# A scan stage with its time-step product of x on two other engines, and its output weights scaled in four groups

## The chip, the cores and the metric

The kernel runs on the 8 cores of one Trainium2 chip, with no exchange between them: each core computes 512 tokens of one of four sequences of 1024. The metric is the device time in microseconds of the slowest core, the median over several runs.

## The reference

A layer: x + SSM(LayerNorm(x)) + FFN(LayerNorm(x)), in float32. The change touches the SSM part, which for 32 heads of 64 channels, 8 groups with 32 states each, is

```python
zxbcdt = (xn @ W_in + b_in) * mup_vector          # z, xBC, dt
x, B, C = split(silu(causal_conv(xBC)))           # 2048, 256, 256 columns
dt = softplus(dt + dt_bias);  a = exp(dt * -exp(A_log))
state[t] = a[t] * state[t - 1] + (dt[t] * x[t]) outer B[t]
y[t] = state[t] @ C[t] + D * x[t]
y = groupnorm(y * silu(z)) * norm_w               # 8 groups of 256 columns
out = y @ W_out + b_out
```

The FFN is a shared expert beside 8 routed ones with a softmax top 2.

## The kernel before

A first part (to about 200 us) prepares high and low half-precision parts of the weights, computes the state that a core's tokens begin with, the convolution's channels and the experts. The second part is the scan over the core's 512 tokens in Q = 4 chunks q of 128 tokens, in each of which G = 8 groups g are worked off; the step number is s = 8q + g, from 0 to 31. Steps are taken in pairs, one even and one odd. The third part multiplies the gate z (its second half of blocks), squares, and multiplies by the output weights (`times_w_out`, line 994).

Every engine has its own program, written out by hand in the same order, and engines wait for one another by semaphores alone; an instruction that waits holds everything behind it on its engine. For each step:

- TensorE (PE) makes the decay exponents (`diff`, lines 805 and 806, two steps ahead), at every odd step the share of the carried state (`carried`, line 843) and of the tokens within the chunk (`within`, line 854) for the pair. At g = 3 it makes the chunk's new state (`states`, line 830).
- ScalarE (ACT) takes the exponentials (`decays`, line 1194; `decay`, line 1182).
- VectorE (DVE) multiplies them with C times B (`weigh`, line 1740), adds D times x to the result (`take_y`, line 1751), updates the state (`new_states`, lines 1727 and 1729), and makes low halves of the gate's weights (`split_low`, line 1452, after steps 9, 11, 13 and 15).
- GpSimd (POOL) sets rows of C apart (`own_rows`, line 1365), spreads the state (`spread`, line 1322, 128 x 1024) and scales C (`scale_c`, line 1373). Of these, `carried` of the next chunk's steps waits for `spread` and `scale_c`.

The operand of `within` and `states` is `xd`, the chunk's x with tokens on partitions, times the time step dt. For the next chunk, q + 1, TensorE turns x in four pieces r of four 128 x 128 transposes (`x_tokens`, line 815), at g = 3 (r = 0 and 1), 5 (r = 2) and 7 (r = 3), into a PSUM bank, and VectorE multiplies from the bank by dt into `xd` (`steps_x`, line 1660).

PSUM has two banks for sums, three "a" banks that ScalarE empties and three "d" banks that VectorE empties. The functions `ring_a` and `ring_d` write down the order of the items in each. An item of an a bank waits until the third item before it has been emptied (`a_slot`); an item of a d bank waits for the item that was in its bank before (`d_slot`). `("xt", q, r)` is the item of the transposes.

The output weights `wo` (16 blocks of 128 x 256) arrive by one DMA and are scaled by `norm_w` in place, all 16 in a row after step 15 (`OUT_NORM_AT`), line 1809. TensorE waits for this (`s_normed`) ahead of `times_w_out`.

Of the kernel before, what the change touches and what calls it, by code (L numbers as in the profile page):

```python
# [17 lines left out]
ALU = mybir.AluOpType  # L18
# [131 lines left out]
def ring_a():  # L150

    out = [("xn", 0, c) for c in range(KC)]
    for what, p in MAIN:
        if what == "tokens":
            out += [("xn", p, c) for c in range(KC)]
        if what == "feed":
            out += ["pc"] * (p == NPREV // 2 - 1) + [("pu", n) for n in pair(p, NPREV)]
        if what == "turn":
            out += [("pxt", n) for n in pair(p, NPREV) if n >= NB]
        if what == "own":  # L160
            out += [("u", n) for n in pair(p, NCONV)]
        if what == "experts":
            out.append(("gate", p))
    out += [("E", 0, 0), ("diff", 0), ("diff", 1)]
    for s in range(Q * G):
        q, g = divmod(s, G)
        if s + 2 < Q * G:
            out.append(("diff", s + 2))
        if s in Z_AT:
            out.append(("z", Z_AT[s]))  # L170
        if g == 1:
            out.append(("E", q, 1))
        if q + 1 < Q and g == 5:
            out.append(("E", q + 1, 0))
    return out + [("z", n) for n in range(Z_AHEAD, NX)]


def ring_d():


    out = []
    for what, p in MAIN:
        out += {"small": ["small"], "gram": [("gram", p)], "spread": [("spread", p)], "tail": ["ptail"],
                "sums": ["sums"], "cum": ["cum"]}.get(what, [])
        if what == "two banks":
            few_from = len(out)
        if what == "three banks":
            few_to = len(out)
        if what == "experts":
            out += [("up", p)] + ["comb"] * (p == 0) + [("bc", p)]  # L190
            out += {NF - 2: [("xt", 0, 0), ("xt", 0, 1)], NF - 1: [("xt", 0, 2), ("xt", 0, 3)]}.get(p, [])
    for s in range(Q * G):
        q, g = divmod(s, G)
        if s % 2 == 0:
            out += [("y", s), ("y", s + 1)]
            continue
        if s == 1:
            out.append(("bt", 0))
        if s == Z_GRAM_AT:
            out.append(("gram", WZ))  # L200
        if s == Z_SCALE_AT:
            out.append(("spread", WZ))
        if s in TOTAL_AT:
            out.append(("ot", TOTAL_AT[s]))
        if q + 1 < Q:
            if g == STATES_AT:
                out.append(("st", q))
            out += [("xt", q + 1, r) for r in X_AT.get(g, [])]
        if q + 2 < Q and g == 5:
            out.append(("bt", q + 1))  # L210
    out += [("wo", g, k) for g in range(G) for k in range(2)]
    return out, few_from, few_to
# [14 lines left out]
def layer_program(nc, x, w_x, w_z, w_small, w_gu, w_out, w_down, par, rows, constf, constb, picks, heads, c_rows, out):  # L227
    ctx = ExitStack()
    with ctx:
# [274 lines left out]
        s_crow = sem("s_crow")  # L504
        s_crep = [sem(f"s_crep{b}") for b in range(2)]
        s_cm = Signal(sem("s_cm"), HALVES)
        s_cs = Signal(sem("s_cs"), HALVES)
        s_g = Signal(sem("s_g"), HALVES)
        s_m = Signal(sem("s_m"), list(range(Q * G)))
# [82 lines left out]
        def _(pe):  # L592
# [215 lines left out]
                last.then_inc(a_full.sem, 1)  # L808

            def x_tokens(q, r):  # L810
                b = d_slot(("xt", q, r))
                if q == 0:
                    pe.wait_ge(s_silu.sem, s_silu.at(max(CONV_ORDER.index(4 * r + k) for k in range(4))))
                for k in range(4):
                    last = nc.tensor.transpose(b[:, span(k)], xbc[:, 4 * r + k, span(q)], ident)  # L815
                last.then_inc(d_full.sem, 1)

            def b_tokens(q):
                b = d_slot(("bt", q))
# [4 lines left out]
            def states(q):  # L824

                b = d_slot(("st", q))
                pe.wait_ge(d_done.sem, d_done.at(("xt", q, 3)))
                for g in range(G):
                    for h in range(4):
                        last = mm(b[S * h:S * (h + 1), g * HP:(g + 1) * HP], bp[:, g, h, :],  # L830
                                  xd[:, (4 * g + h) * HP:(4 * g + h + 1) * HP], start=True, stop=True,
                                  skip_group_check=True)
                last.then_inc(d_full.sem, 1)
# [11 lines left out]

            def within(s):

                g = s % G
                b = d_bank[d_bank_of[("y", s)]]
                pe.wait_ge(s_m.sem, s_m.at(s))  # L850
                for pr in range(2):
                    for e in range(2):
                        h = 2 * pr + e
                        last = mm(b[HP * e:HP * (e + 1), span(pr)], xd[:, (4 * g + h) * HP:(4 * g + h + 1) * HP],  # L854
                                  mb[s % 4][:, span(h)], start=False, stop=True, skip_group_check=True)
                last.then_inc(d_full.sem, 1)
# [141 lines left out]
            for n in range(Z_AHEAD, NX):  # L998
# [2 lines left out]
                if n == Z_AHEAD + 7:  # L1001
                    turn_sums(0)
                gate_input(n)
            pe.wait_ge(s_normed, 1)
            for g in range(G):
                for k in range(2):
                    times_w_out(g, k)
# [5 lines left out]
        def _(act):  # L1013
# [203 lines left out]
            for s in range(Q * G):  # L1217
                q, g = divmod(s, G)
                if s + 2 < Q * G:
                    decays(s + 2)  # L1220
                if s in Z_AT:
                    take_gate(Z_AT[s])
                if s == GATES_AT:
                    for n in range(Z_AHEAD):
                        gate(n)
                if g == 1:
                    decay(q, 1)
                if q + 1 < Q and g == 5:
                    decay(q + 1, 0)
                if s == Z_SPLIT_AT[0]:  # L1230
                    act.wait_ge(s_ffn.sem, s_ffn.at(KC - 1))
                    scale_known(WZ)
                if s in Z_SPLIT_AT:
                    split_high(WZ, Z_SPLIT_AT.index(s), False)
# [17 lines left out]
        def _(pool):  # L1252
# [115 lines left out]
            def scale_c(q, b):  # L1368
# [4 lines left out]
                gp.tensor_tensor(v, v, eb[:, 4 * b:4 * b + 4, :], ALU.mult).then_inc(s_cs.sem, 1)  # L1373
                pool.wait_ge(s_cs.sem, s_cs.at((q, b)))

            own_rows(0, 0)
            own_rows(0, 1)
            scale_c(0, 0)
# [2 lines left out]
            for q in range(Q - 1):  # L1381
                own_rows(q + 1, 1)
                spread(q, 0)
                scale_c(q + 1, 0)
                if q == 0:
                    largest(WZ)
                spread(q, 1)
                scale_c(q + 1, 1)
                if q + 2 < Q:
                    own_rows(q + 2, 0)  # L1390
# [14 lines left out]
        def _(dve):  # L1405
# [381 lines left out]
            for s in range(Q * G):  # L1787
# [15 lines left out]
                for i, at in enumerate(Z_SPLIT_AT):  # L1803
                    if s == (at + 1) // 2 * 2 + 1:
                        split_low(WZ, i, s_lo_z)
                if s == OUT_NORM_AT:
                    dve.wait_ge(s_raw_out, 16)
                    for n in range(NX):
                        ins = v.tensor_scalar(wo[:, n, :], wo[:, n, :], norm_w[:, n:n + 1], None, ALU.mult)  # L1809
                    ins.then_inc(s_normed, 1)  # L1810
                if s in TOTAL_AT:
# [1 line left out]
                if q + 1 < Q:  # L1813
                    if g == STATES_AT:
                        new_states(q)
                    for r in X_AT.get(g, []):
                        steps_x(q + 1, r)
                    if q + 2 < Q and g == 5:
                        decayed_b(q + 1)

# [103 lines left out]
```

## Time and profile before

| what | value |
|---|---|
| median of 3 runs | 340.26 us (339.83 to 340.31) |
| profiled execution, its own time | 341.13 us |
| its span, slowest core (core 1) | 339.3 us |
| spans of the eight cores | 334.1 to 339.3 us |
| busy share on core 1: PE, DVE, ACT, POOL | 89%, 75%, 59%, 30% |
| chain of work that ended last: PE, DVE, DMA | 69%, 15%, 7% |

The page gives the busy time of each engine, the chain followed back from the last instruction, and groups of instructions with what ended the idle time before them. The span lies 1.8 us under the execution's own time, and that execution 0.9 us over the median of the runs. Everything below is read on core 1.

### The profile page before, as it was taken

How to read it: one execution, taken by the hardware profiler on the slowest of the kernel's cores; microseconds unless marked ns; L12 is line 12 of the kernel's file. 1: busy time of each engine (PE TensorE's matmuls, PEld its weight loads, DVE VectorE, ACT ScalarE, POOL GpSimd, SP SyncE). 2: the span in 40 equal slices, each digit the busy share in tenths (PEclk: the TensorE clock that was granted, in tenths of full speed). 3: DMA queues.
4: the chain of work that ended last, by engine and by line, in shares of the span. 5: the costliest groups of instructions: out<-in, count | busy, mean ns of one | idle time of the engine just before them, and what ended most of it. 6: DMA issues, size and time to landing. Idle time of an engine off the chain costs nothing.

```text
span 339.3 us, 6306 instructions; the slowest of 8 cores (334.1 to 339.3 us)
## 1 busy us (share of the span) xinstructions
PE 302.3 (89%) x2423; PEld 194.0 (57%) x2423; DVE 255.7 (75%) x479; ACT 200.7 (59%) x375; POOL 102.8 (30%) x109
## 2 busy tenths in 40 slices
PE   0748987489899999999999899997979999999996
PEld 0715744126455555444444459996957887456884
DVE  3069798987997677889998848879999554964443
ACT  1268073468989989785957355377562577961000
POOL 2130210232523464173314153235532130630300
PEclk9969897959999999989989999999997999998989
DMA  7998400000000000010000282138001010000001
GB/s 205 314 338 270 190 2 0 0 0 3 0 2 1 2 3 1 17 47 0 2 1 0 54 238 85 32 56 257 18 15 33 3 33 0 2 1 0 2 0 62
DMA packets 8157, 19.41 MB, mean 57 GB/s; under 512 B 1024, under 2 KB 5728, under 8 KB 7232
## 3 DMA queue, kind: packets, MB, share of 16 engines
q1 hardware_dynamic: 8128, 19.01, 18.2%
q8 instruction: 19, 0.31, 0.4%
q14 instruction: 10, 0.08, 0.1%
HBM read 17.96 MB, written 1.05 MB: 56 GB/s over the span
## 4 chain that ended last, share of the span: by engine, by line
PE 69%; DVE 15%; DMA 7%; issue 3%; ACT 3%; SPq 2%; POOL 1%; DVEq 0%; ACTq 0%; POOLq 0%
PE bank L610 11%; PE bank L611 10%; PE bank L612 10%; PE bank L994 9%; DMA xbc<-w_gu 7%; PE bank L854 4%; PE bank L843 4%; PE bank L660 3%; DVE late L1552 2%; PE bank L698 2%; PE bank L815 2%; PE bank L797 2%; DVE gu_l L1809 2%; PE bank L805 2%; PE bank L806 2%
## 5 line engine op out<-in xcount | busy, mean ns | idle before, releaser
L1552 DVE SCALAR_TENSOR_TENSOR arena<-arena,parm 128x512 f32<-128x512 f32 x45 | 34.8, 819 | 5.1 <-ACT arena L1053 4.3
L1052 ACT ACTIVATE arena<-bank,ev_bias,ev_scale 128x512 f32<-128x512 f32 x29 | 22.8, 786 | 21.8 <-PE bank L612 14.4
L610 PE MATMUL bank<-xh,gu_h 128*128 128x512 f16 (+1 forms) x68 | 27.5, 405 | 5.1 <-DVE arena L1649 5.0
L1194 ACT ACTIVATE late<-bank,da 128x128 f32<-128x128 f32 x64 | 17.6, 379 | 23.1 <-PE bank L806 23.1
L1552 DVE SCALAR_TENSOR_TENSOR late<-arena,parm,late 128x512 f32<-128x512 f32 x42 | 30.2, 767 | 1.0 <-ACT late L1053 1.0
L994 PE MATMUL bank<-gu_l,xbc 128*128 128x256 f32 x128 | 30.8, 404 | 0.0
L994 PEld LDWEIGHTS bank<-gu_l,xbc 128*128 128x128 f32 x128 | 25.8, 203 | 4.9 <-issue 0.8
L611 PE MATMUL bank<-xl,gu_h 128*128 128x512 f16 (+1 forms) x68 | 27.7, 407 | 0.0
L612 PE MATMUL bank<-xh,gu_l 128*128 128x512 f16 (+1 forms) x68 | 27.7, 407 | 0.0
L1751 DVE SCALAR_TENSOR_TENSOR xbc<-xbc,parm,bank 128x128 f32<-128x128 f32 x64 | 19.2, 341 | 9.9 <-PE bank L854 9.4
L1782 DVE SCALAR_TENSOR_TENSOR wd_l<-bank,gv,wd_l 128x256 f32<-128x256 f32 x32 | 14.0, 480 | 16.2 <-PE bank L994 15.4
L1313 POOL TENSOR_TENSOR arena<-arena 128x512 f16<-128x512 f32 (+1 forms) x9 | 12.3, 1374 | 34.4 <-ACT arena L1116 25.6
L843 PE MATMUL bank<-arena 128*128 128x128 f32 x128 | 19.0, 291 | 3.5 <-DVE arena L1660 2.4
L610 PE MATMUL bank<-late,wx_h 128*128 128x512 f16 (+1 forms) x40 | 16.6, 423 | 5.6 <-DVE wx_l L1452 4.9
L1322 POOL TENSOR_TENSOR arena<-sc,cf 128x1024 f32<-128x1024 f32 x8 | 15.1, 1893 | 20.3 <-DVE sc L1729 15.6
L1552 DVE SCALAR_TENSOR_TENSOR late<-late,parm 128x512 f32<-128x512 f32 x27 | 21.1, 780 | 0.0
L1194 ACT ACTIVATE arena<-bank,da 128x128 f32<-128x128 f32 x64 | 17.7, 385 | 4.1 <-PE bank L806 4.1
L660 PE MATMUL bank<-xbc 128*128 128x128 bf16 (+1 forms) x110 | 10.1, 250 | 11.1 <-DMA xbc<-w_x 9.8
L1649 DVE SCALAR_TENSOR_TENSOR arena<-bank,in_scale,arena 128x512 f32<-128x512 f32 (+1 forms) x17 | 12.7, 745 | 9.4 <-PE bank L612 6.4
L843 PEld LDWEIGHTS bank<-arena 128*128 128x128 f32 x128 | 16.6, 197 | 5.1 <-DVE arena L1660 2.9
L1053 ACT ACTIVATE late<-bank,late 128x512 f32<-128x512 f32 x23 | 18.2, 790 | 0.0
L1137 ACT ACTIVATE arena<-bank,down_s 128x512 f32<-128x512 f32 (+1 forms) x17 | 11.8, 692 | 9.0 <-PE bank L612 8.9
(259 smaller groups left out, 802.1 us busy)
## 6 DMA issues: line engine op xcount, KB each, us to landing
xbc<-w_x SPq DMA_DIRECT2D x4, 640.0 KB, 9.8
xbc<-w_down SPq DMA_DIRECT2D x1, 2176.0 KB, 8.8
arena<-c_rows SPq DMA_DIRECT2D x32, 64.0 KB, 2.4
gu_h<-w_z SPq DMA_DIRECT2D x1, 2048.0 KB, 11.2
gu_l<-w_out SPq DMA_DIRECT2D x1, 2048.0 KB, 11.8
xbc<-w_gu SPq DMA_DIRECT2D x1, 1152.0 KB, 23.1
arena<-x SPq DMA_DIRECT2D x2, 512.0 KB, 8.0
xbc<-w_gu SPq DMA_DIRECT2D x1, 1024.0 KB, 14.3
```

Of the source, the lines that this page charges most:

```text
L610: mm(o, wh, rh, start=start, stop=False)
L611: mm(o, wh, rl, start=False, stop=False)
L612: return mm(o, wl, rh, start=False, stop=stop)
L660: last = mm(b[0:m, 0:m], w, w, start=i == 0 and k == 0, stop=i == PIECES[j] - 1 and k + P >= width, skip_group_check=True)
L843: mm(b[:, span(pr)], sbd[:, g, pr * P:(pr + 1) * P], crep[:, g, :], start=pr == 0, stop=False, skip_group_check=True)
L994: last = mm(b[:, j * D:(j + 1) * D], xbc[:, n, span(2 * k + j)], wo[:, n, :], start=n == 2 * g, stop=n == 2 * g + 1)
L1052: fn(u[n % RU][:, TAPS - 1:UW], b[:, :], ACT.Identity, bias=ev_bias[:, j:j + 1], scale=ev_scale[:, j:j + 1])
L1053: ins = fn(acc[n % RACC], b[:, :], ACT.Identity, bias=tap_bias[:, k:k + 1], scale=tap_scale[:, k:k + 1])
L1194: ins = fn(lb[s % 4][:, span(h)], b[:, span(h)], ACT.Exp, bias=da_own[:, q, 4 * g + h:4 * g + h + 1])
L1322: gp.tensor_tensor(sbd[:, 4 * b:4 * b + 4, :].rearrange("p g (h w) -> p g h w", h=4), sc[:, 4 * b:4 * b + 4, :].unsqueeze(2).broadcast_to( ...
L1552: ins = v.scalar_tensor_tensor(a, uu[:, j:j + TT], w, a, ALU.mult, ALU.add)
L1751: ins = v.scalar_tensor_tensor(xx, xx, d_par[:, 2 * g + k:2 * g + k + 1], b[:, span(k)], ALU.mult, ALU.add)
```

## The change

The three later chunks' products of x and dt leave VectorE: the transposes now go to the a banks, ScalarE copies the bank into `xd`, and GpSimd multiplies `xd` by dt in place, signalled by a new semaphore `s_xs` that `within` and `states` wait for. Chunk 0 stays as it was. And the 16 scalings of the output weights are made in four groups of four, after steps 15, 17, 19 and 21.

```diff
@@ def ring_a():
         if g == 1:
             out.append(("E", q, 1))
+        if q + 1 < Q:
+            out += [("xt", q + 1, r) for r in X_AT.get(g, [])]
@@ def ring_d():
             if g == STATES_AT:
                 out.append(("st", q))
-            out += [("xt", q + 1, r) for r in X_AT.get(g, [])]
@@ semaphores
+        s_xs = Signal(sem("s_xs"), [(q, r) for q in range(1, Q) for r in range(4)])
@@ tensor engine
             def x_tokens(q, r):
-                b = d_slot(("xt", q, r))
+                item = ("xt", q, r)
+                b = a_slot(item) if q else d_slot(item)
...
-                last.then_inc(d_full.sem, 1)
+                last.then_inc(a_full.sem if q else d_full.sem, 1)
 
             def states(q):
 
                 b = d_slot(("st", q))
-                pe.wait_ge(d_done.sem, d_done.at(("xt", q, 3)))
+                if q:
+                    pe.wait_ge(s_xs.sem, s_xs.at((q, 3)))
+                else:
+                    pe.wait_ge(d_done.sem, d_done.at(("xt", q, 3)))
...
             def within(s):
...
+                if q:
+                    pe.wait_ge(s_xs.sem, s_xs.at((q, g // 2)))
                 pe.wait_ge(s_m.sem, s_m.at(s))
...
-            pe.wait_ge(s_normed, 1)
+            pe.wait_ge(s_normed, 4)
@@ scalar engine, loop over s
                 if g == 1:
                     decay(q, 1)
+                if q + 1 < Q:
+                    for r in X_AT.get(g, []):
+                        act.wait_ge(a_full.sem, a_full.at(("xt", q + 1, r)))
+                        fn(xd[:, r * TT:(r + 1) * TT], a_bank[a_full.pos[("xt", q + 1, r)] % RA][:, :],
+                           ACT.Copy).then_inc(a_done.sem, 1)
@@ gpsimd
+            def steps_x(q, r):
+
+                pool.wait_ge(a_done.sem, a_done.at(("xt", q, r)))
+                x = xd[:, r * TT:(r + 1) * TT].rearrange("p (h w) -> p h w", h=8)
+                gp.tensor_tensor(x, x, dt_own[:, q, 8 * r:8 * r + 8].unsqueeze(2).broadcast_to([P, 8, HP]),
+                                 ALU.mult).then_inc(s_xs.sem, 1)
...
                 spread(q, 0)
+                steps_x(q + 1, 0)
+                steps_x(q + 1, 1)
                 scale_c(q + 1, 0)
                 if q == 0:
                     largest(WZ)
+                steps_x(q + 1, 2)
                 spread(q, 1)
+                steps_x(q + 1, 3)
                 scale_c(q + 1, 1)
@@ vector engine, loop over s
-                if s == OUT_NORM_AT:
+                if 0 <= s - OUT_NORM_AT < NX // 2:
                     dve.wait_ge(s_raw_out, 16)
-                    for n in range(NX):
+                    o = (s - OUT_NORM_AT) // 2 * 4
+                    for n in range(o, o + 4):
                         ins = v.tensor_scalar(wo[:, n, :], wo[:, n, :], norm_w[:, n:n + 1], None, ALU.mult)
                     ins.then_inc(s_normed, 1)
...
                         new_states(q)
-                    for r in X_AT.get(g, []):
-                        steps_x(q + 1, r)
```

How this moves instructions is shown at three places. First VectorE, around the scaling of the output weights after step 15 (`gu_l` is the output weights, `arena<-bank,dt` the product by dt, L1740 and L1751 `weigh` and `take_y`). Before:

```order
L1452 SCALAR_TENSOR_TENSOR late<-gu_h,up_s,late 128x1024
L1809 TENSOR_SCALAR gu_l<-gu_l,parm 128x256 x16
L1660 TENSOR_TENSOR arena<-bank,dt 128x512
L1740 TENSOR_TENSOR late<-late,bank 128x512
L1751 SCALAR_TENSOR_TENSOR xbc<-xbc,parm,bank 128x128 x2
```

and after the change (L1834 is the scaling, L1764 and L1775 `weigh` and `take_y`):

```order
L1476 SCALAR_TENSOR_TENSOR late<-gu_h,up_s,late 128x1024
L1834 TENSOR_SCALAR gu_l<-gu_l,parm 128x256 x4
L1764 TENSOR_TENSOR late<-late,bank 128x512
L1775 SCALAR_TENSOR_TENSOR xbc<-xbc,parm,bank 128x128 x2
L1764 TENSOR_TENSOR late<-late,bank 128x512
L1775 SCALAR_TENSOR_TENSOR xbc<-xbc,parm,bank 128x128 x2
L1834 TENSOR_SCALAR gu_l<-gu_l,parm 128x256 x4
L1764 TENSOR_TENSOR arena<-arena,bank 128x512
L1775 SCALAR_TENSOR_TENSOR xbc<-xbc,parm,bank 128x128 x2
L1764 TENSOR_TENSOR arena<-arena,bank 128x512
```

Twelve of the 16 scalings now stand behind later steps' work, and the product that stood after them is gone. Second GpSimd, where chunk 1 turns into chunk 2. Before (L1365 `own_rows`, L1322 `spread`, L1373 `scale_c`):

```order
L1365 TENSOR_TENSOR arena<-xbc,cf 128x512 x2
L1322 TENSOR_TENSOR arena<-sc,cf 128x1024
L1373 TENSOR_TENSOR arena<-arena 128x512
L1322 TENSOR_TENSOR arena<-sc,cf 128x1024
L1373 TENSOR_TENSOR arena<-arena 128x512
```

and after the change (L1386, L1378, L1335 the same three, L1393 the product by dt):

```order
L1378 TENSOR_TENSOR arena<-xbc,cf 128x512 x2
L1335 TENSOR_TENSOR arena<-sc,cf 128x1024
L1393 TENSOR_TENSOR arena<-arena,dt 128x512 x2
L1386 TENSOR_TENSOR arena<-arena 128x512
L1393 TENSOR_TENSOR arena<-arena,dt 128x512
L1335 TENSOR_TENSOR arena<-sc,cf 128x1024
L1393 TENSOR_TENSOR arena<-arena,dt 128x512
L1386 TENSOR_TENSOR arena<-arena 128x512
```

The first two products stand between `spread` and `scale_c`, and one stands ahead of the second `spread` and one behind it. Third ScalarE, around steps 11 to 13 (L1194 `decays`, L1027 the high half of a piece of the gate's weights, L1182 `decay`). Before:

```order
L1194 ACTIVATE arena<-bank,da 128x128 x8
L1027 ACTIVATE late<-gu_h,up_s 128x1024
L1194 ACTIVATE late<-bank,da 128x128 x8
L1182 ACTIVATE arena<-bank 128x512
L1027 ACTIVATE late<-gu_h,up_s 128x1024
```

and after the change (L1202, L1035, L1190 the same, L1239 the copy):

```order
L1202 ACTIVATE arena<-bank,da 128x128 x8
L1239 ACTIVATE arena<-bank 128x512 x2
L1035 ACTIVATE late<-gu_h,up_s 128x1024
L1202 ACTIVATE late<-bank,da 128x128 x8
L1239 ACTIVATE arena<-bank 128x512
L1190 ACTIVATE arena<-bank 128x512
L1035 ACTIVATE late<-gu_h,up_s 128x1024
```

The copies stand between a pair's exponentials and what followed them.

## Rows read from the trace of the kernel before

**Rows 1.** the profiled run's slowest core: span, mean granted TensorE clock
```profile
core 1: 339.3 us, clock 0.935
```

**Rows 2.** waits of core 1's PE, 200 to 303 us: waited for, total us, times, longest
```profile
PE bank L843 <- DVE arena L1660: 2.4, 1, 2.4
PE bank L815 <- DVE xbc L1751: 1.4, 2, 1.0
PE bank L843 <- DVE sc L1729: 0.9, 1, 0.9
```

**Rows 3.** core 1 by stretch: length, busy us per engine, granted clock (PEclk), DMA share, GB/s
```profile
227.40:247.00 19.60, 17.25 (x257) 15.54 (x258) 19.35 (x35) 13.38 (x41) 9.80 (x6) 1.00 0.49 138
254.60:258.60 4.00, 3.81 (x24) 3.14 (x24) 3.33 (x10) 0.00 (x0) 0.00 (x0) 0.57 0.02 4
```

**Rows 4.** timeline of core 1's PE: start us, us, engine, line, operation [idle before <-releaser]
```profile
223.34 0.66 PE L815 MATMUL bank<-cf,xbc 128*128 128x128 f32 x4
...
224.77 1.11 PE L843 MATMUL bank<-arena 128*128 128x128 f32 x8
...
225.81 1.09 PE L854 MATMUL bank<-arena 128*64 128x128 f32 x16
...
226.83 0.40 PE L787 MATMUL bank<-cumb,late 96*128 96x128 bf16 x4
...
231.01 1.10 PE L830 MATMUL bank<-arena 128*32 128x64 f32 x64
...
233.07 0.66 PE L815 MATMUL bank<-cf,xbc 128*128 128x128 f32 x4 [0.96 <-DVE xbc L1751]
...
234.19 0.66 PE L815 MATMUL bank<-cf,xbc 128*128 128x128 f32 x4 [0.46 <-DVE xbc L1751]
...
236.71 1.31 PE L843 MATMUL bank<-arena 128*128 128x128 f32 x8 [0.93 <-DVE sc L1729]
...
237.95 1.09 PE L854 MATMUL bank<-arena 128*64 128x128 f32 x16
...
245.32 1.11 PE L843 MATMUL bank<-arena 128*128 128x128 f32 x8
...
254.62 0.95 PE L843 MATMUL bank<-arena 128*128 128x128 f32 x4 [2.38 <-DVE arena L1660]
...
256.89 1.79 PE L854 MATMUL bank<-late,arena 128*64 128x128 f32 x16
...
258.62 1.10 PE L830 MATMUL bank<-arena 128*32 128x64 f32 x64
```

**Rows 5.** timeline of core 1's DVE
```profile
236.57 1.28 DVE L1660 TENSOR_TENSOR arena<-bank,dt 128x512 f32<-128x512 f32 x2
...
247.04 6.93 DVE L1809 TENSOR_SCALAR gu_l<-gu_l,parm 128x256 f32<-128x256 f32 x16
```

**Rows 6.** core 1 by stretch, the DVE instructions of line 1809 alone
```profile
247.00:248.50 1.50, 1.46 (x6) 1.00 0.04 12
248.50:252.00 3.50, 3.50 (x4) 1.00 0.00 0
```

**Rows 7.** timeline of core 1's POOL
```profile
225.45 1.89 POOL L1322 TENSOR_TENSOR arena<-sc,cf 128x1024 f32<-128x1024 f32 x1
...
240.85 1.85 POOL L1373 TENSOR_TENSOR arena<-arena 128x512 f32<-128x512 f32 x1 [2.23 <-ACT arena L1182]
...
248.56 1.26 POOL L1373 TENSOR_TENSOR arena<-arena 128x512 f32<-128x512 f32 x1 [2.52 <-ACT arena L1182]
249.90 2.08 POOL L1365 TENSOR_TENSOR arena<-xbc,cf 128x512 f32<-128x512 f32 x2
```

**Rows 8.** ScalarE's copies of 128x512 from PSUM, whole run (group of the lines view)
```profile
L1078 ACT ACTIVATE out_t<-bank 128x512 f32<-128x512 f32 x16 | 8.8, 606 | 2.4 <-PE bank L711 1.5 <-PE bank L698 0.9
```

**Rows 9.** last 80 output products, timeline of PE: core 1
```profile
316.81 19.12 PE L994 MATMUL bank<-gu_l,xbc 128*128 128x256 f32 x80
```

**Rows 10.** the same of core 5
```profile
317.36 17.43 PE L994 MATMUL bank<-gu_l,xbc 128*128 128x256 f32 x80
```

More of the change, by code:

```diff
@@ L846, in within @@
             def within(s):
-                g = s % G
+                q, g = divmod(s, G)
                 b = d_bank[d_bank_of[("y", s)]]
+                if q:
+                    pe.wait_ge(s_xs.sem, s_xs.at((q, g // 2)))
                 pe.wait_ge(s_m.sem, s_m.at(s))
```

## Prediction

> **What bounds the kernel now.** I read the cores' spans first [rows 1], then the waits of PE over the scan and after it [rows 2], then the timelines. PE is the bound nearly everywhere. From 200 to 303 us core 1's PE was idle for VectorE in only three places of weight, 4.7 us together [rows 2]; it waited for GpSimd or ScalarE nowhere there. All three places have one cause: from 227.4 to 247.0 us VectorE was busy 19.35 of 19.60 us while PE was busy 17.25 [rows 3], so VectorE ran late with emptying the d banks, and then came the 16 scalings of the output weights in a row, 6.93 us from 247.04 us [rows 5]. The wait for the last product by dt, 2.38 us, is the end of that [rows 4].
>
> The idle time is less than the loss. I take the loss from starts [rows 4]. Undisturbed, four transposes and the 16 pairs of `diff` take 224.77 - 223.34 = 1.43 us, `carried` 225.81 - 224.77 = 1.04, `within` 226.83 - 225.81 = 1.02; `states` (row of 1.10 at 231.01) takes about 1.03 before the next can start.
> 1. Transposes at 233.07 instead of 232.04: 1.03 us.
> 2. The next at 234.19 instead of 233.57 (0.50 for four, as in 1.43 less 16 pairs of 0.058): 0.62.
> 3. `carried` at 236.71 instead of 234.19 + 1.43 = 235.62: 1.09. It then takes 1.24 instead of 1.04: 0.20.
> 4. The wait of 2.38 at 254.62. Behind it PE ran at the lower of its two clock levels: the granted clock is 0.57 from 254.6 to 258.6 us [rows 3], that is mostly 1.2 GHz instead of 2.4. `carried` and `within` took 258.62 - 254.62 = 4.00 us instead of 2.06: 1.94.
>
> The sum is 1.03 + 0.62 + 1.09 + 0.20 + 2.38 + 1.94 = 7.3 us. After 258.62 us no wait of weight is left, so everything to the end would move forward by what is saved here. The waits for the first three places (1.0 us at most) left the clock at 1.00 [rows 3]; only the long one lowered it.
>
> **The change, part by part.**
> *Products by dt off VectorE.* 12 leave. A pair took 1.28 us [rows 5], so each some 0.6 us, 7.2 us in all. Four of them stood between 227.4 and 253.9 us, 2.4 us. What was late there, the emptied banks of steps 10 to 13 and the new state, comes 0.6 us earlier at once; moreover the d banks no longer hold the transposes, so transposes at g = 3 wait for a bank that ScalarE emptied steps ago, and `carried` of step 12 for step 10 instead of for the new state. Items 1 to 3 of the list, 2.94 us, should all go.
>
> *Scalings in four groups.* Without GpSimd beside them, six were done in 1.50 us, 0.25 us each; beside GpSimd's three instructions four took 3.50 us, 0.88 each [rows 6, 7]. Group 1 after step 15 thus costs VectorE 1.0 to 3.5 us instead of 6.93. In the new order GpSimd is busy then (products, `spread`, `scale_c` follow each other), so I take 3.5. VectorE comes to it at 247.0 - 2.4 + about 0.8, for the fourth low half meets GpSimd too: 245.4, and is through at 248.9; two results are emptied by about 250.6, and `carried` of step 19 needs the one of step 16 by then at about 249.9. PE without waits would be there at 249.5. I leave a wait of 0.7 us, too short to lower the clock by the rows above. Groups 2 to 4 stand behind later steps and find a VectorE with time left; PE needs all four only at the output products, 50 us later. Item 4, 4.3 us, thus goes but for 0.7.
>
> The Trainium skill, SBUF — State Buffer, section "SBUF: two separate sides", says that VectorE and GpSimd share one pair of ports under an exclusive lock, so that the later one blocks for a whole instruction; this case's rows agree (0.88 us against 0.25). By the rule alone, each scaling that meets GpSimd would pay a whole instruction of it; that is the second rival below.
>
> *ScalarE's 12 copies.* 128 x 512 from PSUM takes 0.61 us [rows 8]. ScalarE was busy 13.4 of 19.6 us in the dense stretch [rows 3]; two copies there add 1.1 us ahead of a high half, and the exponentials behind it come about 1 us later, still two steps ahead of their use. Cost: nothing, covered by that lead; if the lead were gone, 1.2 us for each of three chunks.
>
> *GpSimd's 12 products.* None is in the trace. Nearest are its other 128 x 512 products with a broadcast operand or in place: 1.04 us (half of 2.08) and 1.26; from above the 128 x 1024 `spread`, 1.89; beside VectorE's low half a 1.26 became 1.85 [rows 7]. I take 1.26, the row of equal size and also in place, and keep 1.04 and 1.89 for the range. Who waits behind them:
> - `states` of chunk 1 needs r = 3. GpSimd starts there at 225.45 [rows 7]: product, `spread`, product end at 225.45 + 1.26 + 1.89 + 1.26 = 229.9. PE asks at 231.0 [rows 4]. Spare 1.1 us, and no wait even at 1.75 us a product.
> - `carried` of step 16 needs `scale_c`, now behind two products. The state was ready at 236.6, where the next row of VectorE begins [rows 5], and will be at 236.0: 236.0 + 1.89 + 2 x 1.26 + 1.26 = 241.7, and 0.6 more if a low half meets it (as 1.85 against 1.26): 242.3, plus 0.1 to 0.3 for hand-overs. PE came to it at 245.32 [rows 4] and will at 245.32 - 2.94 = 242.4. So this is the tight place, 0 to 0.7 us; I take 0.6, as the low half does meet it in the new order.
> - Chunk 3 has more room: there PE also makes products of the gate between, 1.3 us a block, so nothing is charged.
> The other semaphores added to `within` follow products that are older than these.
>
> **Sum.** -7.3 + 0.7 + 0.6 = -6.0 us. Against the profiled execution's own 341.13 us that is 335.1; this execution lay 0.9 us over the median of 340.26, so against the median: **334.2 us**. A measurement of this kernel tells 0.2% (0.7 us) from no change.
>
> **Rivals.**
> *A, the forecast* (65%): 332.0 to 336.0 us. Both allowances gone gives 340.26 - 7.3 = 332.9, and 0.9 less if the low clock over the last 80 output products on core 1 (19.12 us) comes half way to core 5's full-clock 17.43 [rows 9, 10]. That stretch can as well get worse by such an amount, since it moves in time.
> *B, the ports are the new wait* (16%). For: GpSimd gets 12 x 1.26 = 15 us of work more in the stage in which VectorE has its two-input and scaling instructions. If each of the first four scalings pays 1.26 to 1.89 us, group 1 lasts about 6.3 us, 2.8 more than I took; PE then waits 3.5 instead of 0.7, and a wait over 2.4 us lowered the clock (1.94 us). Result: -6.0 + 2.8 + 1.9 = -1.3, 339.0 us. Against: four took 3.50 us beside a GpSimd busy all along [rows 6, 7].
> *C, slow products* (10%): 1.89 us each. At `carried` of step 16 two of them add 2 x 0.63 = 1.3 us, at `states` 0.3: 335.8 us. With the scaling's allowance doubled, 336.5.
> *D, slower than before* (4%): GpSimd becomes the bound. At p us a product, `states` loses 2(p - 1.75), `carried` of step 16 2(p - 1.3), each only once; together 4p - 6.1, which passes 7.3 - 0.7 = 6.6 at p = 3.2 us. The last operand is dt repeated 64 times, which could be slow there; at 4 us: -6.6 + 9.9 = +3.3, 343.6 us. Against: `own_rows` also reads an operand repeated along its last axis and takes 1.04 us.
> *E, nothing changes* (5%): ScalarE's in-order copies hold up the a banks, of which only three exist and which now carry 12 more items; a wait of 0.6 us at each of the 12 gives back 7.2 us: 340.3 us. Against: at most two items stand between a copy and the bank's next use, but PE spends about 0.9 us (a `diff` pair of steps) on them, over a copy's 0.6.
>
> **How the numbers follow.** The likeliest is A, 334.2. The low end, 332.0, is A's; the high end, 337.0, takes in C and the half of B. Left out are about 2 in 10: the rest of B, D, E and the part below. Faster by over 0.2% is A, B and C and a part of E: 0.92; within 0.2%, most of E: 0.04; slower, D: 0.04.
>
> **What would show it.** In the changed profile: PE's waits on VectorE in the scan under 1.5 us instead of 4.7 and none over 1 us; granted clock 1.00 through the scan; the three `states` rows of PE 27.6 - 6.0 = 21.6 us apart (second to third); products on GpSimd at 1.0 to 1.9 us; `scale_c` of chunk 2 released by GpSimd's own queue, not by ScalarE; groups 2 to 4 of the scaling without anyone waiting. Wrong would be: a new wait of PE on GpSimd over 1.5 us, a scaling group over 4 us with a wait on it, waits on ScalarE's copies, or an output stage slower by more than 2 us.

## The result and the profile after

| | before | changed kernel |
|---|---|---|
| median of 18 runs | 340.53 us | 336.29 us |
| ratio, 95% interval | | 0.9895 [0.9868, 0.9922] |
| profiled execution, its own time | 341.13 us | 339.08 us |

The change makes the kernel faster: the medians lie 4.2 us apart, 1.2%. The ratio compares means, 340.4 and 336.9 us, and says 1.1%; two of the 18 executions of the kernel before, 366.4 and 371.9 us, fell into the chip's slower state and are left out of it. The forecast was 6.0 us, with 332.0 to 337.0 us as the range.

The spans of the profiled execution's cores, some of them:

```profile
core 1: 337.3 us, clock 0.953
...
core 7: 333.4 us, clock 0.963
```

Core 1 lies 3.9 us or more behind its neighbours. That is no matter of the scan: it came to the scan 3.4 to 6 us after the others, in the part of the program that the change doesn't touch. I therefore compare a stretch that does not depend on that start, and call it **the scan**: from the start row of the first `c_times_b` to that of the last `within`. On core 1 it ran from 202.40 to 288.04 before, 85.64 us, and from 206.73 to 289.16 now, 82.43 us. What follows the last `within`, to the end of the last 80 output products, I call **the third part**. All times are in us.

| | scan, by core 0 to 7 | third part |
|---|---|---|
| before | 84.25, 85.64, 81.60, 85.58, 86.45, 86.32, 84.25, 86.42 | 47.9, 47.9, 47.0, 47.1, then 44.7 |
| changed | 80.89, 82.43, 80.89, 82.45, 81.09, 82.43, 82.44, 82.42 | 44.7 on all |

PE's waits from 200 to 303 us on core 1, to be held against [rows 2]:

```profile
PE bank L849 <- DVE xbc L1775: 1.9, 1, 1.9
PE bank L799 <- DVE out_t L1742: 0.3, 1, 0.3
PE bank L849 <- issue: 0.2, 1, 0.2
```

Three kinds of wait of 4.7 us together have become one, once, of 1.9 us. It is `carried` of the pair of steps 18 and 19. Core 1 by stretch, against [rows 3] (length, busy us of PE, PEld, DVE, ACT and POOL with their instructions, granted clock):

```profile
227.40:247.00 19.60, 19.40 (x289) 17.77 (x289) 18.07 (x38) 16.85 (x46) 14.74 (x12) 1.00 0.45 142
254.00:258.00 4.00, 2.08 (x24) 1.76 (x23) 4.00 (x10) 0.98 (x2) 1.22 (x2) 1.00 0.00 0
258.00:262.00 4.00, 4.00 (x84) 3.49 (x81) 4.00 (x14) 0.62 (x2) 0.00 (x0) 0.58 0.24 62
```

In the stretch 227.4 to 247.0 PE is now busy 19.40 us, not 17.25: items 1 to 3 of the list are gone. From 258 to 262 the granted clock is 0.58, mostly the lower of its two levels: the low clock behind the wait is still there. PE's rows, `states` of chunk 1 and then those behind the wait, against [rows 4]:

```profile
235.16 1.10 PE L836 MATMUL bank<-arena 128*32 128x64 f32 x64
...
256.53 0.71 PE L849 MATMUL bank<-arena 128*128 128x128 f32 x4 [1.93 <-DVE xbc L1775]
257.18 1.25 PE L862 MATMUL bank<-late,arena 128*64 128x128 f32 x16
258.36 1.93 PE L836 MATMUL bank<-arena 128*32 128x64 f32 x64
```

`states` took 1.93 us there instead of 1.10. On core 0 the same wait left the clock at 1.00:

```profile
250.51 0.71 PE L849 MATMUL bank<-arena 128*128 128x128 f32 x4 [1.93 <-DVE xbc L1775]
...
252.18 1.10 PE L836 MATMUL bank<-arena 128*32 128x64 f32 x64
```

What VectorE did on core 1 ahead of the wait (times on this core are 4.3 us later than before, from the start; L1826 the factors of the gate's scale, L1476 a low half, L1834 the scalings):

```profile
230.32 0.43 DVE L1826 TENSOR_SCALAR ev_scale<-parm,down_s 128x16 f32<-128x16 f32 x1
...
233.71 2.18 DVE L1476 SCALAR_TENSOR_TENSOR late<-gu_h,up_s,late 128x1024 f16<-128x1024 f32 x1
...
247.97 2.91 DVE L1476 SCALAR_TENSOR_TENSOR late<-gu_h,up_s,late 128x1024 f16<-128x1024 f32 x1
250.80 4.57 DVE L1834 TENSOR_SCALAR gu_l<-gu_l,parm 128x256 f32<-128x256 f32 x4
255.29 0.68 DVE L1764 TENSOR_TENSOR late<-late,bank 128x512 f32<-128x512 f32 x1
255.88 0.60 DVE L1775 SCALAR_TENSOR_TENSOR xbc<-xbc,parm,bank 128x128 f32<-128x128 f32 x2
...
257.51 1.14 DVE L1834 TENSOR_SCALAR gu_l<-gu_l,parm 128x256 f32<-128x256 f32 x4
```

and GpSimd beside it (L1393 the product by dt, L1335 `spread`, L1386 `scale_c`, L1378 `own_rows`), against [rows 7]:

```profile
229.67 1.04 POOL L1393 TENSOR_TENSOR arena<-arena,dt 128x512 f32<-128x512 f32 x1
...
242.57 3.02 POOL L1393 TENSOR_TENSOR arena<-arena,dt 128x512 f32<-128x512 f32 x2
...
246.90 1.04 POOL L1393 TENSOR_TENSOR arena<-arena,dt 128x512 f32<-128x512 f32 x1
247.90 1.89 POOL L1335 TENSOR_TENSOR arena<-sc,cf 128x1024 f32<-128x1024 f32 x1
249.75 2.02 POOL L1393 TENSOR_TENSOR arena<-arena,dt 128x512 f32<-128x512 f32 x1
251.74 1.31 POOL L1386 TENSOR_TENSOR arena<-arena 128x512 f32<-128x512 f32 x1
253.13 2.08 POOL L1378 TENSOR_TENSOR arena<-xbc,cf 128x512 f32<-128x512 f32 x2
```

The fourth low half took 2.91 us where before it took 1.67, the first four scalings 4.57, and only then came `weigh` and the emptied result of step 16 (255.88), on which PE was waiting. GpSimd ran without a pause from 246.90 to 255.2 us. Where GpSimd is idle, four scalings take 1.14 us (257.51). ScalarE's 12 copies, 0.60 us each, against [rows 8]:

```profile
L1239 ACT ACTIVATE arena<-bank 128x512 f32<-128x512 f32 x12 | 6.9, 602 | 16.8 <-PE bank L818 16.8
```

and the last 80 output products, against [rows 9, 10], now at full clock on every core:

```profile
316.44 17.43 PE L1002 MATMUL bank<-gu_l,xbc 128*128 128x256 f32 x80
```

### The profile page after: what moved, and what is told of

Same layout as the page of the kernel before. It is cut to its first block, busy times and chain, and to the rows that moved or that the text cites. A ratio compares the mean times of both kernels' runs of the same rounds, so it can differ in the third digit from the quotient of the medians.

```text
span 337.3 us, 6344 instructions; the slowest of 8 cores (329.7 to 337.3 us)
## 1 busy us (share of the span) xinstructions
PE 293.9 (87%) x2423; PEld 192.6 (57%) x2423; DVE 252.1 (75%) x467; ACT 206.5 (61%) x387; POOL 116.1 (34%) x121
## 4 chain that ended last, share of the span: by engine, by line
PE 58%; DVE 25%; DMA 7%; issue 5%; SPq 2%; ACT 1%; POOL 0%; DVEq 0%; ACTq 0%; POOLq 0%
PE bank L1002 8%; PE bank L612 8%; DMA xbc<-w_gu 7%; PE bank L614 7%; PE bank L613 7%; DVE late L1576 6%; DVE arena L1576 4%; PE bank L862 4%; PE bank L849 4%; PE bank L818 3%; PE bank L662 3%; PE bank L700 2%; PE bank L799 2%; PE bank L807 2%; PE bank L808 2%
## 5 line engine op out<-in xcount | busy, mean ns | idle before, releaser
L612 PE MATMUL bank<-xh,gu_h 128*128 128x512 f16 (+1 forms) x68 | 26.7, 392 | 8.6 <-DVE arena L1673 6.8
L1002 PE MATMUL bank<-gu_l,xbc 128*128 128x256 f32 x128 | 28.2, 380 | 0.0
L613 PE MATMUL bank<-xl,gu_h 128*128 128x512 f16 (+1 forms) x68 | 26.5, 390 | 0.0
L614 PE MATMUL bank<-xh,gu_l 128*128 128x512 f16 (+1 forms) x68 | 26.5, 390 | 0.0
L1002 PEld LDWEIGHTS bank<-gu_l,xbc 128*128 128x128 f32 x128 | 24.2, 190 | 4.1 <-DVE wd_l L1806 0.8
L1775 DVE SCALAR_TENSOR_TENSOR xbc<-xbc,parm,bank 128x128 f32<-128x128 f32 x64 | 19.3, 343 | 8.8 <-PE bank L862 8.3
L1202 ACT ACTIVATE late<-bank,da 128x128 f32<-128x128 f32 x64 | 17.6, 387 | 5.2 <-PE bank L808 5.2
L1335 POOL TENSOR_TENSOR arena<-sc,cf 128x1024 f32<-128x1024 f32 x8 | 15.1, 1893 | 16.3 <-DVE sc L1753 14.5
L612 PE MATMUL bank<-late,wx_h 128*128 128x512 f16 (+1 forms) x40 | 15.5, 396 | 5.6 <-DVE wx_l L1476 4.9
L1202 ACT ACTIVATE arena<-bank,da 128x128 f32<-128x128 f32 x64 | 17.8, 392 | 3.8 <-PE bank L808 3.8
L849 PE MATMUL bank<-arena 128*128 128x128 f32 x128 | 17.8, 281 | 2.1 <-DVE xbc L1775 1.9
L662 PEld LDWEIGHTS bank<-xbc 128*128 128x128 bf16 (+1 forms) x110 | 9.1, 119 | 15.5 <-issue 9.7
L849 PEld LDWEIGHTS bank<-arena 128*128 128x128 f32 x128 | 15.9, 192 | 3.2 <-DVE xbc L1775 2.1
```

The source lines that it names most:

```text
L612: mm(o, wh, rh, start=start, stop=False)
L613: mm(o, wh, rl, start=False, stop=False)
L614: return mm(o, wl, rh, start=False, stop=stop)
L662: last = mm(b[0:m, 0:m], w, w, start=i == 0 and k == 0, stop=i == PIECES[j] - 1 and k + P >= width, skip_group_check=True)
L849: mm(b[:, span(pr)], sbd[:, g, pr * P:(pr + 1) * P], crep[:, g, :], start=pr == 0, stop=False, skip_group_check=True)
L1002: last = mm(b[:, j * D:(j + 1) * D], xbc[:, n, span(2 * k + j)], wo[:, n, :], start=n == 2 * g, stop=n == 2 * g + 1)
```

## The experiments

Theory 1 is the forecast's list: items 1 to 3 hang on the products by dt, item 4 on the row of 16 scalings, and what is left over in the changed kernel is VectorE held up by GpSimd around the first group. The main rival is that VectorE's total load counts, wherever it is taken away. In most profiles of the experiments the scan is the same on all cores to 0.1 us or takes one of two lengths, so I read it beside the time. Each ratio is against the kernel before, run beside it: a median of 339.8 us for the first four, 339.7 for the next four, 339.4 for the last two.

**The changed kernel again.** No edit.

> The changed kernel once more, as the measure for its neighbours. Both theories: 336 us, some 4 to 5 us under the kernel before; one wait of PE of about 1.9 us on VectorE at carried of step 19, with the low clock behind it.

335.23 us, ratio 0.9872 [0.9837, 0.9908]; scan 80.9 on two cores and 82.4 on six, third part 44.7. It is the measure for the next three, which ran beside it.

**Only the products moved.**

```diff
-                if 0 <= s - OUT_NORM_AT < NX // 2:
+                if s == OUT_NORM_AT:
                     dve.wait_ge(s_raw_out, 16)
-                    o = (s - OUT_NORM_AT) // 2 * 4
-                    for n in range(o, o + 4):
+                    for n in range(NX):
...
-            pe.wait_ge(s_normed, 4)
+            pe.wait_ge(s_normed, 1)
```

> Only the products by dt moved, the 16 scalings in a row after step 15 as before. Theory 1 (the forecast's list: items 1 to 3, 2.9 us, belong to the products, item 4 to the row of scalings): the row still stands in front of the results of steps 16 and 17 and now meets a GpSimd that is busy to the end of own_rows, so the long wait stays or grows; about 2 to 3 us under before, 337.5 to 339. Rival (VectorE's total load is what counts, 7.2 us of products taken away): 334 to 336.

340.06 us, ratio 1.0025 [1.0000, 1.0051]; scan 86.4 to 86.8. Half of the change, the half that takes 7.2 us of work off VectorE, is worth nothing alone. PE's wait:

```profile
PE bank L849 <- DVE xbc L1775: 5.1, 1, 5.1
```

VectorE's low half and scalings:

```profile
244.63 2.90 DVE L1476 SCALAR_TENSOR_TENSOR late<-gu_h,up_s,late 128x1024 f16<-128x1024 f32 x1
247.45 7.71 DVE L1833 TENSOR_SCALAR gu_l<-gu_l,parm 128x256 f32<-128x256 f32 x16
```

This core came to the scan 1.0 us later than core 1 of the kernel before. Less that, the row of scalings begins at 246.5 and ends at 254.2, where it had begun at 247.0 and ended at 254.0: everything that VectorE gained was lost again, the low half going from 1.67 to 2.90 us and the row from 6.93 to 7.71. PE came 2.9 us earlier to step 16 and waited 5.1 us instead of 2.4 at steps 18 and 19. So the gain of items 1 to 3 is real and turned into a longer wait some 15 us later. I had expected 2 to 3 us to survive; the rival, that load as such counts, is refuted.

**Only the groups.** The kernel before with the edit just shown in the other direction.

> Only the scaling in four groups, products by dt left on VectorE. Theory 1: GpSimd is idle when group 1 runs (246.0 to 248.6 us in the profile before), so a group takes 1.0 us, PE's wait of 2.38 us and the low clock behind it (4.3 us) go, items 1 to 3 stay: about 336.2, as much as the whole change brings. Rival (the row of scalings is harmless once the products are gone, and each part brings its share of VectorE's time): under 2 us gain, 338.5 or more.

334.77 us, ratio 0.9854 [0.9817, 0.9891]; scan 80.7 to 80.9 on all cores. PE's waits on core 1:

```profile
PE bank L815 <- DVE xbc L1751: 1.0, 2, 0.6
PE bank L843 <- DVE sc L1729: 0.9, 1, 0.9
```

VectorE (L1452 the fourth low half, L1810 scalings):

```profile
246.68 1.68 DVE L1452 SCALAR_TENSOR_TENSOR late<-gu_h,up_s,late 128x1024 f16<-128x1024 f32 x1
248.28 1.13 DVE L1810 TENSOR_SCALAR gu_l<-gu_l,parm 128x256 f32<-128x256 f32 x4
```

The waits of items 1 to 3 are still there; item 4 is gone, since the first group met an idle GpSimd and took 1.13 us. The time is 1.4 us below what I expected. Core 1's scan fell by 4.9 us instead of 4.3, and the three cores whose scan had been 86.3 to 86.5 us, longer than core 1's, by 5.5 to 5.7. This half alone brings as much as the whole change.

**The groups later, with the products moved.**

```diff
-OUT_NORM_AT = 15
+OUT_NORM_AT = 19
```

> The changed kernel with the four groups after steps 19, 21, 23 and 25 instead of 15 to 21. Theory 1 (group 1, 4.6 us long beside GpSimd's products, makes the one wait that is left, 1.9 us, and the 1.9 us of low clock behind it): PE has no wait over 0.5 us on VectorE in the scan, 3 to 4 us less than the changed kernel run beside it, about 333. Rival (the wait comes from the fourth low half and the ring of banks): the wait stays at 1 us or more and the time within 1 us of the changed kernel.

332.58 us, ratio 0.9795 [0.9765, 0.9824]; scan 78.7 on all eight cores. PE's waits:

```profile
PE bank L799 <- DVE out_t L1742: 0.3, 1, 0.3
PE bank L849 <- issue: 0.2, 1, 0.2
```

The rival, a wait that stays, did not come. Nothing is left of the waits on VectorE in the loop over steps, and the scan is 6.9 us shorter than core 1's before, where the list said 7.3. It is the better version; the place of the first group costs the changed kernel 2.2 us of scan on some cores and 3.7 on the others, among them the slowest.

**Less work on GpSimd at that place.**

```diff
+                if q == 2 and r >= 2:
+                    one_column = xd[:, r * TT:r * TT + 1]
+                    gp.tensor_tensor(one_column, one_column, dt_own[:, q, 8 * r:8 * r + 1], ALU.mult).then_inc(s_xs.sem, 1)
+                    return
```

> The changed kernel, but GpSimd's products r = 2 and 3 of chunk 2 are made on one column instead of 512 (that part of x stays unscaled). These are the products beside which the fourth low half took 2.9 us and the first group of scalings 4.6 us. If VectorE's lateness at step 19 comes from GpSimd, it arrives 1.5 to 2.5 us earlier there, PE's wait of 1.9 us falls under 0.5 us, and the scan (first c_times_b to last within) goes from 80.9 to 82.4 us down to about 79. Rival (the group of four is too long by its own work): the wait stays above 1.2 us.

332.86 us, ratio 0.9816 [0.9779, 0.9853]; scan 79.3. VectorE and GpSimd:

```profile
243.79 2.05 DVE L1480 SCALAR_TENSOR_TENSOR late<-gu_h,up_s,late 128x1024 f16<-128x1024 f32 x1
245.76 3.82 DVE L1838 TENSOR_SCALAR gu_l<-gu_l,parm 128x256 f32<-128x256 f32 x4
```

```profile
242.73 0.19 POOL L1395 TENSOR_TENSOR arena<-arena,dt 128x1 f32<-128x1 f32 x1
242.87 1.89 POOL L1335 TENSOR_TENSOR arena<-sc,cf 128x1024 f32<-128x1024 f32 x1
244.72 1.17 POOL L1395 TENSOR_TENSOR arena<-arena,dt 128x1 f32<-128x1 f32 x1
246.01 1.26 POOL L1386 TENSOR_TENSOR arena<-arena 128x512 f32<-128x512 f32 x1
247.35 2.08 POOL L1378 TENSOR_TENSOR arena<-xbc,cf 128x512 f32<-128x512 f32 x2
```

Low half 2.05 instead of 2.91, scalings 3.82 instead of 4.57: VectorE is 1.6 us earlier, PE's longest wait 0.6 us, a little over the 0.5 that I expected, with no low clock behind it (1.00 from 206 to 285 us on every core). The scalings are still slow because `scale_c` and `own_rows` run beside them. That GpSimd holds VectorE up is thus shown by taking its work away, not only by the rows' coincidence.

**Two scalings at a time.**

```diff
-                if 0 <= s - OUT_NORM_AT < NX // 2:
+                if 0 <= s - OUT_NORM_AT < NX:
                     dve.wait_ge(s_raw_out, 16)
-                    o = (s - OUT_NORM_AT) // 2 * 4
-                    for n in range(o, o + 4):
+                    o = s - OUT_NORM_AT
+                    for n in range(o, o + 2):
...
-            pe.wait_ge(s_normed, 4)
+            pe.wait_ge(s_normed, 8)
```

> The changed kernel with two scalings after each odd step from 15 to 29 instead of four after 15, 17, 19, 21. Group 1 then takes about 2.3 us instead of 4.6, VectorE is 2.3 us earlier at step 16's result, so PE's wait of 1.9 us goes and no low clock follows: scan about 79 us, time within 1 us of the kernel with late groups (332.6). Rival (any scaling after step 15 still meets GpSimd and costs PE a wait): scan 80 us or more.

332.52 us, ratio 0.9805 [0.9765, 0.9846]; scan 78.7, third part 45.4 (0.7 longer on every core: the groups after steps 27 and 29 stand among VectorE's products for the gate, and PE waits 0.4 to 0.5 us for GpSimd, whose work follows them). The first two:

```profile
246.25 2.40 DVE L1834 TENSOR_SCALAR gu_l<-gu_l,parm 128x256 f32<-128x256 f32 x2
```

So scalings may stand after step 15; four of them may not.

**GpSimd's products twice**, on the kernel with late groups.

```diff
+                if (q, r) != (1, 0):
+                    pool.wait_ge(s_spare, 4 * (q - 1) + r)
+                gp.tensor_tensor(spare.rearrange("p (h w) -> p h w", h=8), x,
+                                 dt_own[:, q, 8 * r:8 * r + 8].unsqueeze(2).broadcast_to([P, 8, HP]), ALU.mult).then_inc(s_spare, 1)
```

> The kernel with late groups, each of GpSimd's 12 products preceded by the same product into a spare buffer. A product took 1.04 us alone, so p becomes 2.1 us. By the forecast's own working (4p - 6.1): 2 to 3 us of new waits of PE on GpSimd, nearly all at carried of step 16 behind scale_c; scan 78.7 + 2 to 3, and 1.9 more if the low clock follows. That GpSimd has room to spare: scan under 79.5.

334.75 us, ratio 0.9869 [0.9834, 0.9903]; scan 81.2, 2.5 us more. PE's waits (L852 `carried`, L839 `states`):

```profile
PE bank L852 <- DVE xbc L1782: 1.6, 1, 1.6
PE bank L839 <- POOL arena L1400: 1.5, 1, 1.5
```

GpSimd ahead of the two waits (L1398 the product into the spare buffer, L1400 the second one, L1389 `scale_c`) and PE behind the later one:

```profile
227.73 1.04 POOL L1398 TENSOR_TENSOR wd_l<-arena,dt 128x512 f32<-128x512 f32 x1
228.73 2.02 POOL L1400 TENSOR_TENSOR arena<-arena,dt 128x512 f32<-128x512 f32 x1
...
242.59 1.26 POOL L1389 TENSOR_TENSOR arena<-arena 128x512 f32<-128x512 f32 x1
243.95 1.13 PE L852 MATMUL bank<-arena 128*128 128x128 f32 x8 [1.62 <-DVE xbc L1782]
```

The sum is near what the forecast's formula gives, 2.2 at p = 2.08 us, but not its shares: `states` of chunk 1 waited 1.5 us instead of 0.7, as the pair ahead of it took 3.0 us (227.73 to 230.75) beside a low half of VectorE. The profile puts the wait at `carried` (243.95, step 16) down to VectorE, whose emptied result had been there since 243.1; `scale_c` ended at 243.85, 0.1 us before PE went on, so it was `scale_c`. The forecast's rival D would need p of about 3.2 us; the product takes 1.04.

**ScalarE's copies twice**, on the same kernel.

```diff
+                        if (q, r):
+                            act.wait_ge(s_spare, 4 * q + r)
+                        fn(spare, a_bank[a_full.pos[("xt", q + 1, r)] % RA][:, :], ACT.Copy).then_inc(s_spare, 1)
```

> The kernel with late groups, each of ScalarE's 12 copies made twice, the first into a spare buffer. If the copies are covered by the two steps that the exponentials run ahead, as the forecast has it, 0.5 us more each costs nothing or up to 0.5 us: scan 78.7 to 79.2. Rival (ScalarE is near its limit and the three a banks with it): 0.3 us or more at each of the nine places where copies stand, scan above 81.

333.51 us, ratio 0.9836 [0.9801, 0.9870]; scan 80.1, 1.4 us more. PE's waits on the copies' line:

```profile
PE bank L810 <- ACT arena L1245: 0.8, 3, 0.3
PE bank L615 <- ACT arena L1245: 0.3, 1, 0.3
```

Neither expectation held. The copy is covered as it is, but with little room: it is the a bank that PE waits for, two items after a pair of copies, 0.3 us at a time, and not the exponentials.

**The kernel before, profiled again.**

> The kernel before, profiled once more. In its first profile the third part (last within to the end of the last 80 output products) took 47.0 to 47.9 us on cores 0 to 3 and 44.7 on cores 4 to 7; in the changed kernel and in every experiment so far 44.7 on all eight. If that was an accident of the one execution, the third part is 44.7 us on most cores here and the scan 81.6 to 86.5 us again. Rival (the change frees the third part too, by 2 to 3 us on die 0): 47 us again on cores 0 to 3.

338.74 us for this one execution; scan 84.2 to 86.5 again, third part 44.7 on all eight cores. The 2.3 to 3.2 us by which cores 0 to 3 were longer there in the first profile belonged to that execution and are no part of the gain.

**Late groups, products left on VectorE.**

> The kernel before with the groups after steps 19, 21, 23, 25, products by dt left on VectorE. If items 1 to 3 of the list belong to the products alone and item 4 to the row of scalings alone, the place of the groups does not matter here: scan 80.7 us as with groups_only, time within 0.5 us of it (334.8), and 2 us more than late groups with the products moved (332.6). Rival: the late groups push other work of VectorE and the scan grows beyond 81.5.

334.70 us, ratio 0.9858 [0.9831, 0.9885]; scan 80.7 on five cores, 81.2 to 81.7 on three, where the longest wait at the transposes was 1.1 to 1.5 us instead of 0.6. Without GpSimd's products the place of the groups hardly matters: 334.70 us here, 334.77 with the early groups.

Put together, the scan by what was done:

| products by dt | 16 in a row | four groups from step 15 | four groups from step 19 |
|---|---|---|---|
| on VectorE | 84.2 to 86.5 (one core once 81.6) | 80.7 to 80.9 | 80.7 to 81.7 |
| moved | 86.4 to 86.8 | 80.9 to 82.4 | 78.7 |

## Why the prediction was right, and by how much it missed

Direction and mechanism came as forecast; the size was 4.2 us instead of 6.0. That the time lies in the stated range is in part luck: 336.29 us is above the 336.0 to which A, the forecast itself, reached, and inside the 337.0 only by what was added for C and half of B. C's own time, 335.8 to 336.5, holds the measured one, but its cause is absent, since a product took 1.04 us alone and not 1.89. By its steps:

1. *The list of 7.3 us.* Right. With every item gone the scan is 78.7 us against core 1's 85.64, 6.9 us. The reading from starts, not from idle times (4.7 us), is what made it so.
2. *Items 1 to 3 go with the products.* Right, seen in the busy time of PE from 227.4 to 247.0. But alone they are worth nothing, which the forecast did not say: it added up the two parts of the change, and the table shows that they don't add.
3. *The wait of 0.7 us at step 19.* **This is the step that failed, the term that was mis-sized.** The forecast had VectorE begin the first group at 245.4 and end it at 248.9. Less the 4.3 us by which this core started later, it began at 246.5 and ended at 251.0, and the result of step 16 was emptied at 252.2 instead of 250.6. The forecast had taken 0.88 us a scaling from [rows 6]; beside a GpSimd without pauses it was 1.14. And it had charged one low half 0.8 us, where the four grew by 0.5 (2.18 against 1.66), 0, 0.6 and 1.2 us. The wait was 1.9 us, 2.2 in the length of the scan.
4. *The clock.* The forecast took the wait for too short to lower it, as waits of 1.0 us were. At 1.9 us it fell on five of the eight cores, which have 82.4 us where the others have 80.9 to 81.1: 1.4 us. With five such cores of eight (six in the repeated run) the slowest is likely one of them, as it was in both profiles, so I count it in full. The forecast also read core 1's 1.94 us of low clock as the price of a wait of 2.4 us. In the kernel before, the same wait of 2.38 us lowered the clock on five of the seven cores that had it, and in its second profile on two of eight.
5. *`carried` of step 16, 0.6 us.* Right place, 0.2 us. The forecast's own terms gave no more: 242.3 plus 0.1 to 0.3 against PE at 242.4 is 0 to 0.2, and the 0.6 counts the low half a second time. On this core, less the 4.3 us, PE came at 242.4 and went on at 242.6. The two products took 3.02 us beside the low half, where the forecast had 2.52 and 0.6; alone one takes 1.04, the lowest of the three rows that bounded it. The two waits were also added in full, though a PE that comes 0.6 us later from step 16 finds all but 0.1 of the 0.7 at step 19 gone. By its own times the forecast should have been 6.6 us, further from the measured size.
6. *Copies and the products' other waits at nothing.* Right for the kernel as it stands; for the copies the reason given, that the exponentials run ahead, was not what limits them.

With the measured terms, -7.3 + 2.2 + 1.4 + 0.2 is -3.5 us; core 1's scan is shorter by 3.2. Core for core it is 3.1 to 5.4 us on six cores, 1.8 on core 6 and 0.7 on core 2. Rival B, that the ports are the new wait, was the nearer one in kind: it had the group at 6.3 us and the wait at 3.5, with the clock falling behind it, and they were 4.57 and 1.9, between its figures and the forecast's 3.5 and 0.7. Core 2's scan before was 81.60 us, without item 4, so it gained only 0.7.

Of the signs that the prediction named, one of those for being wrong came: a scaling group over 4 us with a wait on it. PE's waits on VectorE were 1.9 us at once, not under 1.5 with none over 1; the clock fell on five cores; and the `states` rows of chunks 1 and 2 lie 23.2 us apart on core 1 (235.16 and 258.36) instead of 21.6, where late groups brought 20.8. The products took 1.04 us alone and up to 2.02 beside VectorE, where 1.0 to 1.9 was named. The others held: no wait over 0.2 us for GpSimd, none on the copies, `scale_c` of chunk 2 directly behind GpSimd's products, later groups without anyone waiting, and an output stage that is not slower.

Open is why the clock falls on some cores and not on others after the same wait. Open is also why a core at times comes to the scan 4 us late. It happened on one core in the profile after. In all six of the changed kernel's runs above 338 us one core's span is 1.9 to 4.0 us longer than the next, which fits, but only one of them was traced, and no run was made for it.

## What to carry to other kernels

Work moved off a late engine pays only up to the next place at which that engine is late: follow the waits past the first one removed, and test the parts alone, since here one part alone was worth nothing and the other alone as much as both. With the scalings out of its way, the first part brought 2.1 us after all (334.70 against 332.58). A queue that gets more work may hold up the very engine that it relieves, as GpSimd did here; put the short instructions that suffer beside it where it is idle. And a wait should be costed with the clock that follows it, on as many cores as it reaches.

## What the runs showed of the hardware

In these traces VectorE's scalings and low halves, whose operands all lie in SBUF, and GpSimd's instructions never progress together: one waits for what is left of the other. The four scalings of the first group ended at 255.37, and the four instructions of GpSimd beside them at 251.8, 253.05, 254.2 and 255.2: about one scaling for each. In the kernel before, a scaling of 128 x 16 elements took 1.28 us and ended at 227.37, with a `spread` that ended at 227.34 [rows 7]:

```profile
226.09 1.28 DVE L1802 TENSOR_SCALAR ev_scale<-parm,down_s 128x16 f32<-128x16 f32 x1
```

In the changed kernel it took 0.43 us, ending at 230.75, where a product of 1.04 us ended at 230.71 (230.32 and 229.67 above). In the experiment with less work for GpSimd, a product of one column took 0.19 us and, beside a low half, 1.17 us. `weigh` and `take_y`, which read a PSUM bank, were not held up; this `weigh` ran beside the product of 246.90:

```profile
246.86 0.68 DVE L1764 TENSOR_TENSOR arena<-arena,bank 128x512 f32<-128x512 f32 x1
```

It goes either way. On core 2 of the kernel before, `scale_c` came 1.6 us after the row of scalings had begun, as on core 1 (1.5 us):

```profile
246.33 4.28 DVE L1809 TENSOR_SCALAR gu_l<-gu_l,parm 128x256 f32<-128x256 f32 x16
```

```profile
247.95 3.78 POOL L1373 TENSOR_TENSOR arena<-arena 128x512 f32<-128x512 f32 x1 [2.63 <-DMA arena<-c_rows]
```

Here GpSimd paid, 3.78 us instead of 1.26, the row took 4.28 us instead of 6.93, and PE had no wait at item 4. The Trainium skill, SBUF — State Buffer, section "SBUF: two separate sides", says that whichever engine starts first holds the shared ports for its whole instruction. The pairs of rows above agree. Which engine comes next when both have work is another matter: on core 1 GpSimd came between the scalings, and on core 2 it waited for all that were left, some ten. Why is open. That each short instruction pays a long one is what the 4.57 us for four show, and core 2 shows that it need not.

The granted clock fell to the lower level after some of PE's longer waits, and the same wait did not always do it. After 1.9 us it fell on five of eight cores and on six in the repeated run, after 2.4 us on five of seven and on two of eight, after 5.1 us on all eight (means of 0.52 to 0.72 of full from 255 to 262 us). After 1.5 and 1.6 us it stayed at 1.00 on all. And in the first profile of the kernel before, cores 0 to 3 had means of 0.90 to 0.97 over most of the third part without any wait of PE there.
